# Whole float32 products in every chunk of the gated network

**Trace summary.** One profiled execution on the slowest core, in us unless ns is written; L12 is line 12 of the kernel. 1 busy time (PEld: TensorE's weight loads), 2 busy tenths in 40 slices (PEclk: granted clock), 3 DMA queues, 4 the chain that ended last, 5 costly groups with the idle time before them and its releaser, 6 DMA issues.

```text
span 427.6 us, 10503 instructions; the slowest of 8 cores (421.3 to 427.6 us)
## 1 busy us (share of the span) xinstructions
PE 390.6 (91%) x3789; PEld 276.9 (65%) x3789; DVE 335.2 (78%) x764; ACT 297.4 (70%) x605; POOL 186.9 (44%) x289
## 2 busy tenths in 40 slices
PE   6599788999997999999989899998999999989897
PEld 5445344457885677665545577776768687768687
DVE  4778789985137584979998889999899898965675
ACT  1318586884325475776678779899899999978742
POOL 6277551200001031222386959572939491841022
PEclk9869899999999999999999989999999999999999
DMA  6555222500001212123001070101010101010000
GB/s 163 124 128 143 69 63 59 138 4 2 1 0 24 54 23 57 33 73 109 3 3 28 2 205 16 33 2 40 15 27 2 41 2 39 2 40 15 2 14 25
DMA packets 26946, 19.43 MB, mean 45 GB/s; under 512 B 4208, under 2 KB 23664, under 8 KB 26896
## 3 DMA queue, kind: packets, MB, share of 16 engines
q1 hardware_dynamic: 24304, 17.59, 16.3%
q10 hardware_dynamic: 2592, 1.18, 1.1%
HBM read 8.60 MB, written 0.52 MB: 21 GB/s over the span
## 4 chain that ended last, share of the span: by engine, by line
PE 45%; DVE 13%; POOL 11%; issue 11%; ACT 10%; SPq 5%; DMA 4%; POOLq 0%; DVEq 0%; ACTq 0%
PE psum L85 17%; POOL local_qk L1539 5%; PE psum L593 4%; POOL local_rlength L1551 4%; DVE attention_row_max L631 4%; SPq L290 4%; ACT local_prob_q L1491 3%; PE psum L576 3%; PE psum L546 3%; PE psum L1961 2%; PE psum L1297 2%; PE psum L356 1%; PE psum L1272 1%; PE psum L881 1%; PE psum L1318 1%
## 5 line engine op out<-in xcount | busy, mean ns | idle before, releaser
L631 DVE TENSOR_REDUCE attention_row_max<-psum 128x2 f32<-128x512 f32 x128 | 81.8, 683 | 19.3 <-PE psum L546 18.2
L675 ACT ACTIVATE attention_prob<-psum 128x512 f32<-128x512 f32 x128 | 71.7, 598 | 27.0 <-PE psum L576 25.2
L1539 POOL TENSOR_TENSOR local_qk<-local_terms 128x256 f32<-128x256 f32 x64 | 46.3, 745 | 28.1 <-DVE local_terms L1363 28.0
L1551 POOL TENSOR_TENSOR local_rlength<-local_length_held,base_minus_half 128x8 f32<-128x8 f32 x32 | 53.4, 1670 | 2.7
L1491 ACT ACTIVATE local_prob_q<-psum,local_bias,local_rlength 128x128 f32<-128x128 f32 x128 | 48.3, 464 | 4.2 <-DVE local_bias L1398 4.0
L85 PE MATMUL psum<-local_w_qkv_parts,local_shifted_parts 128*128 128x512 f32 x144 | 45.4, 425 | 3.8 <-DVE local_terms L1363 1.4
L85 PE MATMUL psum<-network_hid,network_h_parts 128*128 128x512 f32 x192 | 47.2, 399 | 0.0
L576 PE MATMUL psum<-attention_q_stack,attention_k_stack 64*128 64x256 bf16 x256 | 41.0, 279 | 5.0 <-ACT attention_prob L675 2.1
L546 PE MATMUL psum<-attention_k_stack,attention_q_stack 64*128 64x256 bf16 x256 | 40.4, 285 | 4.3 <-DMA attention_k_stack<-attention_qk_part 1.9
L1363 DVE TENSOR_TENSOR local_terms<-psum,local_rotary 128x512 f32<-128x512 f32 x64 | 40.9, 681 | 1.0 <-ACT local_squares L1450 0.9
L85 PEld LDWEIGHTS psum<-network_hid,network_h_parts 128*128 128x128 f32 x192 | 35.1, 188 | 9.6 <-issue 1.7
(11 more groups left out here) (230 smaller groups left out, 957.1 us busy)
## 6 DMA issues: line engine op xcount, KB each, us to landing
attention_q_stack<-attention_qk_part SPq DMA_DIRECT2D x48, 64.0 KB, 2.0
attention_k_stack<-attention_qk_part SPq DMA_DIRECT2D x30, 64.0 KB, 2.0
local_v_middle<-local_v SPq DMA_DIRECT2D x12, 132.0 KB, 2.3
local_w_qkv<-in_local_w_qkv SPq DMA_DIRECT2D x2, 768.0 KB, 6.5
attention_k_stack<-attention_qk_part ACTq DMA_DIRECT2D x18, 64.0 KB, 2.3
network_whole<-in_ffn_h SPq DMA_DIRECT2D x1, 1024.0 KB, 7.9
network_hid<-in_ffn_h SPq DMA_DIRECT2D x1, 1024.0 KB, 7.2
gated_w<-in_gated_w SPq DMA_DIRECT2D x2, 384.0 KB, 4.5
```

Source lines behind the costliest of these rows:

```text
L631: self.nc.vector.tensor_reduce(self.row_max[m % 2][:, :, 2 * u + e], self.scores_q[e], AX.X, ALU.max).then_inc(self.max_found, 1)
L675: self.nc.scalar.activation(self.prob[u % 4][:, e, :, :], self.scores_k[e], ACT.Exp, scale=float(HD) ** -0.5).then_inc(self.exp_done, 1)
L1539: nc.gpsimd.tensor_tensor(to[:, :, e, :], own[:, :, e, :], other[:, :, 1 - e, :], ALU.add).then_inc(self.added, 1)
L1551: nc.gpsimd.tensor_tensor(self.rlength[m % T_RING][:, use, :], self.length2_held[:, use, :], self.consts["minus_half"][:, 0:LHEADS], ALU.p ...
```

**Timings so far.**

- time, median of 3 runs: 428.29 us (427.93 to 428.6)
- profiled execution: 429.45 us; span of its slowest core 427.6 us, of the 8 cores 421.3 to 427.6 us
- mean granted TensorE clock: 0.976 on core 0, 0.980 to 0.988 on the others
- busy, of the span: PE 390.6 us (91%), DVE 335.2 (78%), ACT 297.4 (70%), POOL 186.9 (44%)
- chain that ended last: PE 45%, DVE 13%, POOL 11%, issue 11%, ACT 10%, SPq 5%, DMA 4%

**Task.**

```python
x = layernorm(x + attn0(x))     # 16 heads of 8, rotary
x = layernorm(x + ffn0(x))      # 128 -> 512 -> 512 -> 512 -> 128, silu and gelu
x = layernorm(x + attn1(x))     # 16 heads of 8
x = layernorm(x + local(x))     # two layers, below; x is [32, 256, 128] float32

def _layer(x, wqkv, qs, ksc, wo, lg, lb, w1, b1, w2, b2):
    q, k, v = split(shift_token(x) @ wqkv, 3)      # 8 heads of 64
    q, k = rotary_xpos(l2norm(q) * qs, l2norm(k) * ksc)
    x = x + local_attention(q, k, v) @ wo          # windows of 64
    h = shift_token(x)
    h = (h - mean(h)) / sqrt(var(h) + 1e-05) * lg + lb
    a, g = split(h @ w1 + b1, 2)                   # w1: 128 x 2*341
    x = x + (a * gelu(g)) @ w2 + b2                # w2: 341 x 128
    return x
```

**Modification.** Chunks 0 to 6 multiply whole operands, as chunk 7 does. `w1_parts`, `w2_parts`, `normed_parts` and `hid_parts` are gone, with the ScalarE copies that rounded them and the VectorE subtractions that made the rests. `normed` and the hidden blocks now have two buffers each, taken in turn by chunk. The lists of all five engines are laid anew, in every stage and not in the gated network alone. Nothing else is changed: the local layers' projections keep their split operands, and the number of the `busy` matmuls is the same.

```diff
-        self.w1_parts = [sb(f"w1_parts{i}", [P, 2, 2, GB, P], F32R) for i in range(2)]
-        self.w2_parts = [sb(f"w2_parts{i}", [P, 2, GB, D], F32R) for i in range(2)]
         self.shifted = sb("shifted", [P, SEQ])
-        self.normed = sb("normed", [P, SEQ])
-        self.normed_parts = [sb(f"normed_parts{i}", [P, 2, SEQ], F32R) for i in range(2)]
+        self.normed = [sb(f"normed{i}", [P, SEQ]) for i in range(2)]
         self.gate = [sb(f"gate{i}", [P, SEQ]) for i in range(2)]
-        self.whole = [sb(f"whole{i}", [P, SEQ]) for i in range(GB)]
-        self.hid_parts = sb("hid_parts", [P, 2, GB, SEQ], F32R)
+        self.hid = [[sb(f"hid{i}_{m}", [P, SEQ]) for m in range(GB)] for i in range(2)]
...
-        pe.wait_ge(self.normed_split, c + 1)
-        pe.wait_ge(self.weights_split, 2 * (layer + 1))
+        pe.wait_ge(self.normed_ready, c + 1)
         for m in range(GB):
             at_up[m].take(pe, (self.hid_whole, GB * c + m + 1))
-            for to, e in ((at_up[m].halves[1], 1), (at_up[m].halves[0], 0)):
-                mm = split_matmul(nc, to, lambda a: self.w1_parts[layer][:, a, e, m, :],
-                                  lambda b: self.normed_parts[c % 2][:, b, :], True, True)
+            for e in (1, 0):
+                mm = nc.tensor.matmul(at_up[m].halves[e], self.w1[layer][:, e, m, :], self.normed[c % 2][:, :], start=True, stop=True)
             mm.then_inc(self.up_done, 1)
             yield
 
         for k in range(GB):
-            pe.wait_ge(self.hid_ready, GB * c + k + 1)
+            pe.wait_ge(self.hid_whole, GB * c + k + 1)
             if k == 0:
                 at_out.take(pe, (self.out_taken, c + 1))
-            mm = split_matmul(nc, at_out.halves[0], lambda a: self.w2_parts[layer][:, a, k, :],
-                              lambda b: self.hid_parts[:, b, k, :], k == 0, k == GB - 1)
+            mm = nc.tensor.matmul(at_out.halves[0], self.w2[layer][:, k, :], self.hid[c % 2][k][:, :], start=(k == 0), stop=(k == GB - 1))
...
-        if place == 0:
-            act.wait_ge(self.w_in, 16 * self.N_LOADS * 2)
-            nc.scalar.copy(self.w1_parts[layer][:, 0], self.w1[layer][:, :, :, :]).then_inc(self.weights_hi, 1)
-            nc.scalar.copy(self.w2_parts[layer][:, 0], self.w2[layer][:, :, :]).then_inc(self.weights_hi, 1)
-            yield
-
         def take_gate(m):
             act.wait_ge(self.up_done, GB * c + m + 1)
             at_least(act, self.hid_whole, GB * c + m - 1)
             nc.scalar.activation(self.gate[(GB * c + m) % 2][:, :], at_up[m].halves[1], ACT.Gelu,
                                  bias=self.b1[layer][:, 1, m:m + 1]).then_inc(self.gate_done, 1)
 
-        def round_hid(m):
-            act.wait_ge(self.hid_whole, GB * c + m + 1)
-            if m == 0:
-                at_least(act, self.out_done, c)
-            nc.scalar.copy(self.hid_parts[:, 0, m, :], self.whole[m][:, :]).then_inc(self.hid_hi, 1)
-
         act.wait_ge(self.zt_done, c + 1)
-        at_least(act, self.normed_split, c)
         at_least(act, self.up_done, GB * (c - 1))
+        if c == 0:
+            act.wait_ge(self.w_in, 16 * self.N_LOADS * 2)
         gain, offset = self.gain_offset[layer][:, 0:1], self.gain_offset[layer][:, 1:2]
-        nc.scalar.activation(self.normed[:, :], at_z.halves[1], ACT.Identity, bias=offset, scale=gain).then_inc(self.normed_whole, 1)
-        nc.scalar.activation(self.normed_parts[c % 2][:, 0, :], at_z.halves[1], ACT.Identity,
-                             bias=offset, scale=gain).then_inc(self.normed_ready, 1)
-        yield
-
-        for m in range(GB + 2):
-            if m < GB:
-                take_gate(m)
-            if m >= 2:
-                round_hid(m - 2)
+        nc.scalar.activation(self.normed[c % 2][:, :], at_z.halves[1], ACT.Identity, bias=offset, scale=gain).then_inc(self.normed_ready, 1)
+        yield
+
+        for m in range(GB):
+            take_gate(m)
...
-        if place == 0:
-            if layer == 0:
-                dve.wait_ge(*self.region_free)
-                nc.vector.memset(self.shifted[:, 0:1], 0.0).then_inc(self.cleared, 1)
-                nc.vector.memset(self.x1T.all.rearrange("p (b t) -> p b t", b=BATCH)[:, :, 0:1], 0.0).then_inc(self.cleared, 1)
-            for i, (weight, parts) in enumerate(((self.w1[layer][:, :, :, :], self.w1_parts[layer]),
-                                                 (self.w2[layer][:, :, :], self.w2_parts[layer]))):
-                dve.wait_ge(self.weights_hi, 2 * layer + i + 1)
-                write_rest(nc, parts[:, 1], weight, parts[:, 0]).then_inc(self.weights_split, 1)
+        if c == 0:
+            dve.wait_ge(*self.region_free)
+            nc.vector.memset(self.shifted[:, 0:1], 0.0).then_inc(self.cleared, 1)
+            nc.vector.memset(self.x1T.all.rearrange("p (b t) -> p b t", b=BATCH)[:, :, 0:1], 0.0).then_inc(self.cleared, 1)
             yield
 
         def gated_hidden(m):
             dve.wait_ge(self.gate_done, GB * c + m + 1)
-            at_least(dve, self.hid_ready, GB * (c - 1) + m + 1)
-            nc.vector.scalar_tensor_tensor(self.whole[m][:, :], at_up[m].halves[0], self.b1[layer][:, 0, m:m + 1],
+            at_least(dve, self.out_done, c - 1)
+            nc.vector.scalar_tensor_tensor(self.hid[c % 2][m][:, :], at_up[m].halves[0], self.b1[layer][:, 0, m:m + 1],
                                            self.gate[(GB * c + m) % 2][:, :], ALU.add, ALU.mult).then_inc(self.hid_whole, 1)
 
 
@@ -1893,20 +1863,8 @@
         self.ln.apply(nc, dve, at_t.tiles[0], c + 1)
         yield
 
-        dve.wait_ge(self.normed_ready, c + 1)
-        parts = self.normed_parts[c % 2]
-        write_rest(nc, parts[:, 1, :], self.normed[:, :], parts[:, 0, :]).then_inc(self.normed_split, 1)
-        yield
-        def hidden_rest(m):
-            dve.wait_ge(self.hid_hi, GB * c + m + 1)
-            write_rest(nc, self.hid_parts[:, 1, m, :], self.whole[m][:, :], self.hid_parts[:, 0, m, :]).then_inc(self.hid_ready, 1)
-
-
-        for m in range(GB + 2):
-            if m < GB:
-                gated_hidden(m)
-            if m >= 2:
-                hidden_rest(m - 2)
+        for m in range(GB):
+            gated_hidden(m)
...
-        "busy0 7, project0 2, busy0 1, project0 1, busy0 1, project0 3, rank0 2, busy0 2, rank0 2, busy0 1, rank0 3, "
...
+        "busy0 5, project0 2, busy0 1, project0 1, busy0 1, project0 3, rank0 2, busy0 2, rank0 1, busy0 1, rank0 2, "
...
```

More of the change, by code:

```diff
@@ L1617, in __init__ @@
             "t_done", "zt_done", "up_done", "out_done", "turned_out")
[L1618 to L1621, removed]
+        self.normed_ready, self.gate_done, self.hid_whole, self.both_added, self.out_taken = sems(
+            "normed_ready", "gate_done", "hid_whole", "both_added", "out_taken")
     N_LOADS = 5
@@ L1686, in last_tensor @@
             for e in (1, 0):
-                mm = nc.tensor.matmul(at_up[m].all[:, P * e:P * e + P], self.w1[1][:, e, m, :], self.normed[:, tokens],
+                mm = nc.tensor.matmul(at_up[m].all[:, P * e:P * e + P], self.w1[1][:, e, m, :], self.normed[c % 2][:, tokens],
                                       start=True, stop=True)
@@ L1695, in last_tensor @@
                 at_out.take(pe, (self.out_taken, c + half + 1))
-            mm = nc.tensor.matmul(at_out.all[:, 0:P], self.w2[1][:, k, :], self.whole[k][:, tokens],
+            mm = nc.tensor.matmul(at_out.all[:, 0:P], self.w2[1][:, k, :], self.hid[c % 2][k][:, tokens],
                                   start=(k == 0), stop=(k == GB - 1))
@@ L1710, in last_scalar @@
         if half == 0:
-            act.wait_ge(self.normed_split, c)
-        nc.scalar.activation(self.normed[:, tokens], at_z.all[:, 0:P], ACT.Identity, bias=gain_offset[:, 1:2],
+            act.wait_ge(self.up_done, GB * (c - 1))
+        nc.scalar.activation(self.normed[c % 2][:, tokens], at_z.all[:, 0:P], ACT.Identity, bias=gain_offset[:, 1:2],
                              scale=gain_offset[:, 0:1]).then_inc(self.normed_ready, 1)
@@ L1738, in last_vector @@
             dve.wait_ge(self.gate_done, n + 1)
-            if half == 0:
-                dve.wait_ge(self.hid_ready, GB * (c - 1) + m + 1)
-            nc.vector.scalar_tensor_tensor(self.whole[m][:, tokens], at_up[m].all[:, 0:P], self.b1[1][:, 0, m:m + 1],
+            if half == 0 and m == 0:
+                dve.wait_ge(self.out_done, c - 1)
+            nc.vector.scalar_tensor_tensor(self.hid[c % 2][m][:, tokens], at_up[m].all[:, 0:P], self.b1[1][:, 0, m:m + 1],
                                            self.gate[n % 2][:, 0:P], ALU.add, ALU.mult).then_inc(self.hid_whole, 1)
```

**After the run.** The edit saved 0.54% of the run time.

The changed kernel takes 426.89 us (median) against 428.96 us for the kernel before on the same chip: a ratio of 0.9946, 95% interval 0.9924 to 0.9967, so 0.5% or about 2.3 us faster. The profiled executions do not show this difference. Their spans average 423.4 us over the cores before and 423.5 us after, and the slowest cores stand at 427.6 and 425.7 us. By the same mean of eight spans, it is 422.4 us over the 11 executions that the ratio counts after, and 424.8 us over 15 of the kernel before that were timed beside the experiments. The profiled executions do show two shifts, nearly equal and opposite.

A forecast was written before the change was run, and what follows sets the result against it. Three engines were taken as nearly full from 260 to 380 us, with PE becoming the limit; 2 to 3 us there plus about 2 us after 380 us made 4.5 us less, 423.8 us, range 417 to 429.5 us.

The forecast's parts named there:

- the full stretch from 260 to 380 us: Where PE, ScalarE and VectorE are nearly full: 2 to 3 us to be won from PE's 7 us of idle time.
- the new order of the attention stages: Attention stages: no gain counted in the 4.5 us sum; the slower case had the new lists order them no better.
- way to a slower result: PE already the true limit, its 3 to 4 us undiminished, attention order no better: 431 us; slower by over 0.2%, chance 0.18.
- a shorter chain of waits: After 380 us, where chunks 5 and 6 run on latency: the shorter chain gives about 2 us.
- PE would become the limit from 260 to 380 us: From 260 to 380 us: extra products eat about 2.5 of PE's 7 us idle time, making PE the limit.
- the dearer products: Nine whole products per chunk, 0.05 to 0.08 us more each: about 0.6 us a chunk, 3 to 4 us over seven chunks.
- freed time on ScalarE and VectorE: From 260 to 380 us: about 10 us of roundings off ScalarE and about 10 us of rests off VectorE, in full queues.

**Why the prediction was wrong in the total, and which of its steps held.**

**What was said.** The forecast was 423.8 us, 4.5 us less: 2 to 3 us in the full stretch from 260 to 380 us, 2 us behind it, and nothing from the new order of the attention stages. Even its way to a slower result had that order "no better", and not worse. Measured were 2.3 us less (426.89 us against 428.96, ratio 0.9946, 0.9924 to 0.9967).

**The step that failed: the new lists ahead of the changed code were counted as zero.** With the new early lists alone, and the split products and late lists as before, the kernel takes 433.71 us against 429.17: 3.5 us slower (ratio 1.0082, 1.0052 to 1.0112). With the changed kernel's products and late lists but the old early lists it takes 423.30 us, 5.7 us faster (ratio 0.9866, 0.982 to 0.9912). That is the main cause of the measured outcome: a gain of 5.7 us in and around the gated network, of which the re-laid attention and network stages give 3.5 back. Lists "laid anew in every stage" are a change to every stage, and need a term of their own even where no instruction changes.

**The gain behind the attention stages was sized well.** From the last row maximum of the second attention to the end of the span it is 207.9 us before and 203.2 after, 4.7 us less where 4.5 were forecast; the timed difference with the old early lists is 5.7 us. It is spread about as forecast: from the first gate to the last squares of the local layers (282 to 371 us on the slowest core before) the traces differ by 1.2 us, and 1.0 us was won between the last row maximum and that gate; behind the squares it is 2.6 us, where 2 us were forecast from a shorter chain of waits.

**That PE would become the limit from 260 to 380 us holds for PE's own work.** PE's busy time there rose from 113.0 to 117.1 of 120 us. Three more whole products in each of seven chunks, 0.43 us each and 9.0 us in all, lengthened the kernel by 9.0 us. So PE's work is paid in full here, and it follows that the dearer products were too, though no run took them alone. The forecast had 0.42 us for a product of split operands, pipeline tail included, and 0.5 us for a whole one. Both are too high, and the difference is right. In the chain of the kernel after a whole product of 256 columns takes 0.43 us (six records in 1.29 us). In the chain of the kernel before two split products in a full queue took 0.71 us, 0.36 us each:

```profile
389.00 0.71 PE psum L85 x6
```

Over 63 products 0.07 us more are 4.4 us; PE's busy time from the last row maximum on rose by 3.2 us on core 4; 3 to 4 us were forecast. By the Trainium skill, "FP8 and Floating Point Precision", TensorE Precision Notes, true FP32 takes four passes through the array. An estimate from it, 256 columns four times at 2.4 GHz, is 0.43 us, and the trace agrees.

**That freed time on ScalarE and VectorE is worth only what PE leaves idle was too simple.** With copies and subtractions of the old size put back into the changed kernel, waited for by nobody, it takes 3.8 us more (ratio to the kernel before 1.0035 against 0.9946), and 4.4 of the 4.7 us are gone, 3.1 of them between the first gate and the last squares, where PE is fullest. So PE was near full and work on these two engines still cost time. The likely reason, not shown by itself, is that each engine hands the next its input, so that work in any of the three queues delays a hand-over. "PE is the limit" and "ScalarE and VectorE set the pace" were not rivals here.

**The products alone bring next to nothing.** With whole products and all the old lists the kernel takes 429.90 us, ratio 0.9985 (0.9952 to 1.0018). From the last row maximum on it is 207.5 us, against 207.9 with split products: 0.9 us lost up to the last squares and 1.4 us won behind them. VectorE and ScalarE have the light load of the changed kernel (163 and 161 us on core 4) and spend the rest idle. The prediction read the freed microseconds as if the order followed by itself. It was the late lists, laid to the lighter load, that turned about 10 us freed on each of two engines into 5 us of the kernel. Whether such late lists would gain with the split products stays open: the one made for them by rule took 447.83 us, with VectorE standing 4.0 us for a rounding placed too late.

**Where the early loss lies.** It has two parts in the traces, each seen in four kernels with the old early lists and four with the new. From the first matmul on `network_h_parts` (in the GELU network) to the last row maximum it is, on average over the cores, 121.0 to 121.2 us with the old lists and 122.7 to 122.8 with the new: 1.7 us, with hardly any scatter. What in the order makes it was not taken apart. From the start to that matmul it is 95.4 us on average with the old lists and 96.9 with the new. These 1.5 us are less sure, as the four kernels of each kind spread over 94.4 to 96.0 and 95.9 to 97.9 us. The granted clock has a part in them. On core 4 of the changed kernel, in steps of 2 us:

```profile
core 4: us, PE busy (x) PEld busy (x) DVE busy (x) ACT busy (x) POOL busy (x), PEclk, DMA share, GB/s
...
58.00:60.00 2.00, 1.39 (x18) 0.61 (x18) 1.97 (x3) 0.88 (x2) 1.33 (x2) 1.00 0.42 109
60.00:62.00 2.00, 0.62 (x8) 0.37 (x8) 1.90 (x9) 0.69 (x3) 1.01 (x4) 1.00 0.06 16
62.00:64.00 2.00, 1.64 (x14) 0.66 (x15) 2.00 (x5) 1.62 (x3) 0.05 (x1) 0.89 0.00 0
64.00:66.00 2.00, 2.00 (x20) 0.82 (x18) 1.49 (x3) 0.84 (x2) 0.00 (x0) 0.50 0.00 0
66.00:68.00 2.00, 1.81 (x18) 0.67 (x10) 1.22 (x3) 1.09 (x3) 0.00 (x0) 0.76 0.03 8
```

The same core of the kernel before:

```profile
core 4: us, PE busy (x) PEld busy (x) DVE busy (x) ACT busy (x) POOL busy (x), PEclk, DMA share, GB/s
...
58.00:60.00 2.00, 1.95 (x28) 0.93 (x26) 1.91 (x5) 2.00 (x5) 1.58 (x3) 1.00 0.43 111
60.00:62.00 2.00, 1.70 (x17) 0.86 (x20) 1.93 (x6) 2.00 (x5) 1.79 (x2) 1.00 0.35 87
62.00:64.00 2.00, 1.47 (x21) 0.62 (x14) 1.90 (x9) 0.90 (x3) 1.04 (x4) 1.00 0.44 115
64.00:66.00 2.00, 1.85 (x14) 0.72 (x14) 2.00 (x5) 1.41 (x3) 0.01 (x1) 1.00 0.15 27
```

In the new order PE is busy for 2.0 of the 4 us from 58 us on (3.65 before), with 1.32 us of idle time behind a row maximum of VectorE, as its timeline shows (start us, us, engine, line, instruction, idle before and releaser):

```profile
60.77 0.41 PE L546 MATMUL psum<-attention_k_stack,attention_q_stack 64*128 64x256 bf16 x4 [1.32 <-DVE attention_row_max L631]
```

In the steps behind it the granted clock falls to 0.50, 1.2 GHz, and sixteen records of L593 that take 1.07 us elsewhere take 1.93. The Trainium skill, "TensorE: Matmul & The Clock Gate", Part 1: The HAM clock gate, says that the array's clock is gated by how busy the array has lately been; the order of events in these rows agrees. Between 55 and 95 us the cores of the changed kernel spend 4.7 us at half clock on average, worked out from the mean granted clock of that window, against 0.4 us in the kernel before; the four kernels with the new lists have 4.7 to 6.6 us there and the four with the old 0.4 to 1.2 us. Over the whole first 100 us the difference is smaller, 18.9 against 17.3 us on average. As time at half clock costs at most half its length, the clock can account for at most about 0.8 of the 1.5 us; the order itself leaves PE idle there as well, and the two were not separated.

**What to carry to other kernels.**

When a change moves work and re-lays fixed lists at once, price each stretch whose order changes, also those whose instructions stay, and test the two apart by splicing lists at a common point; a landmark that every core passes shows shifts of half a microsecond that whole spans hide. Freed time on an engine may be worth next to nothing until the order is laid to it: here 10 us on each of two engines gave 0.4 us in the old order and 4.7 us in the new one. Where three engines that hand work to one another are all over 85% busy, more work on any side can cost time: here 9.0 us on PE cost 9.0, and the work put back on ScalarE and VectorE together cost 4.4. So neither idle shares nor "the one bottleneck" should cap such a gain.

**What the runs showed of the hardware that was not expected.**

The stretch behind the last row maximum repeats to within 0.1 us over all eight cores (203.1 to 203.2 us in the changed kernel), while the stretch from the start to the first matmul on `network_h_parts` spreads from 94.4 to 99.8 us in the same execution. The half clock of the first 100 us comes and goes by core, and nearly all of the scatter between the cores' spans is made there: the two cores with about 10 us at half clock reach that matmul at 94.4 and 95.1 us, the two with 28 and 30 us at 99.8 and 99.3 us.

VectorE's subtractions of 256 columns into the spare tiles took 570 ns on average from 260 to 380 us, but on core 4 their median is 418 ns, like the 417 ns of the hidden rests in the kernel before, and the longest took 961 ns (937 before). On core 4 with the work put back, a pair with nothing beside it on GpSimd took 0.75 us, and a pair beside GpSimd's products for `local_qk` took 1.79 us:

```profile
307.16 1.60 POOL L1539 TENSOR_TENSOR local_qk<-local_terms 128x256 f32<-128x256 f32 x2
307.25 1.79 DVE L1880 TENSOR_TENSOR gated_spare<-base_xT 128x256 fp32r<-128x256 f32 x2
...
392.86 0.75 DVE L1880 TENSOR_TENSOR gated_spare<-base_xT 128x256 fp32r<-128x256 f32 x2
```

The hidden rests did the same: on core 4 of the kernel before, two of them took 1.46 us at 371.0 us beside `local_qk`, and three took 1.10 us at 281.2 us beside another GpSimd instruction (L1551). So in these rows the price of such a subtraction depends on what GpSimd does at that moment.
